# SyncE's order of transfers: the fetch of unit 1 behind the sending of unit 2, and one weights' tile behind all of them

## The edit

SyncE issues the same transfers with the same waits; their order in the program changes, in the pre section and all body sections. Before: fetch 0, fetch 1, (tile 18 of the earlier section,) send 2, tile 9, send 3, fetch 2, fetch 3. After: fetch 0, (tile 18,) send 2, fetch 1, send 3, fetch 2, fetch 3, tile 9. In the pre section there is no tile 18 at this place.

```diff
                 move_v(pre)
                 for n in range(2):
                     move_out(pre, n)
-                for n in range(2):
-                    move_in(pre, n)
+                move_in(pre, 0)
 
                 def first_tiles(sec, n0):
 
                     move_out(sec, 2)
-                    load_stream(c, n0, TILES["pre"] + 9)
+                    move_in(sec, 1)
                     move_out(sec, 3)
                     move_in(sec, 2)
                     move_in(sec, 3)
+                    load_stream(c, n0, TILES["pre"] + 9)
 
                 with sp.Fori(0, BODIES - 1) as g:
                     sec = Section("body", c, g)
...
                     for n in range(2):
                         move_out(sec, n, 4)
-                    for n in range(2):
-                        move_in(sec, n, 4)
+                    move_in(sec, 0, 4)
                     load_stream(c, g * (TILES["body"] // RING), TILES["pre"] + 18)
```

## What the kernel has to compute

```python
xq, xk, xv = ...            # 32 query heads, 8 key/value heads, 128 wide, from one projection
xq, xk = _apply_rope(xq, cos, sin), _apply_rope(xk, cos, sin)
scores = jnp.einsum('bqhd,bkhd->bhqk', xq, xk) * scale
scores = jnp.where(causal, scores, -1e30)
probs = jax.nn.softmax(scores, axis=-1)
out = jnp.einsum('bhqk,bkhd->bqhd', probs, xv).reshape(b, s, N_HEADS * HEAD_DIM)
attn_output = jnp.einsum('bsd,hd->bsh', out, Wo)
x = x + attn_output
```

## Where the time went without the edit

| | |
|---|---|
| Median of 3 runs | 2679.9 us (2677.69 to 2685.8) |
| Profiled execution, its own time | 2682.5 us |
| Its span | 2680.6 us |
| TensorE matmul busy | 2653.0 us, 99% |
| VectorE, ScalarE, GpSimd busy | 1814.2, 1229.9, 505.7 us |
| TensorE waiting for VectorE's `wide` of L1442 (o_lo) | 7.6 us in all, 4 times, longest 2.3 us |
| TensorE waiting for VectorE's `p_t` of L1418 | 5.1 us in all, 8 times |
| ScalarE waiting at L1067 (`moved_hi`) for a fetch | 37.1 us in all, 38 times |
| `turned_rows<-turned`, 512 KB | 56 issues, median 3.0 us to landing |
| `w_raw_sb<-stream`, 512 KB | 369 issues, median 3.8 us to landing |

### Profiler output for the unedited kernel

One profiled execution on the slowest core, in us unless ns is written; L12 is line 12 of the kernel. 1 busy time (PEld: TensorE's weight loads), 2 busy tenths in 40 slices (PEclk: granted clock), 3 DMA queues, 4 the chain that ended last, 5 costly groups with the idle time before them and its releaser, 6 DMA issues.

```text
span 2680.6 us, 40312 instructions
## 1 busy us (share of the span) xinstructions
PE 2653.0 (99%) x12624; PEld 2227.0 (83%) x12624; DVE 1814.2 (68%) x3548; ACT 1229.9 (46%) x2481; POOL 505.7 (19%) x676
## 2 busy tenths in 40 slices
PE   8999999999999999999999999999999999999999
PEld 7987888888888888888888888888888888888887
DVE  4447777777645777777654777777764577777765
ACT  3335545545324555555423544455532455555542
POOL 0003222222002222222100322222200222222210
PEclk9999999999999999999999999999999999999999
DMA  8543444443442444444244344444334244444423
GB/s 281 196 138 126 148 143 134 140 133 121 133 157 95 146 150 140 149 136 140 72 143 150 130 140 152 135 141 133 118 127 158 99 150 149 140 148 137 141 72 134
DMA packets 222754, 373.78 MB, mean 139 GB/s; under 512 B 21297, under 2 KB 137393, under 8 KB 222129
## 3 DMA queue, kind: packets, MB, share of 16 engines
q1 hardware_dynamic: 210976, 343.85, 38.5%
q10 hardware_dynamic: 11664, 28.49, 3.0%
HBM read 306.12 MB, written 67.18 MB: 139 GB/s over the span
## 4 chain that ended last, share of the span: by engine, by line
PE 94%; DVE 2%; DMA 2%; ACT 1%; issue 1%; SPq 0%; DVEq 0%; ACTq 0%
PE mm L684 25%; PE mm L685 25%; PE mm L686 24%; PE ob L684 3%; PE ob L686 3%; PE ob L685 3%; PE ptb L684 2%; PE ptb L685 2%; PE ptb L686 2%; PE sc L694 1%; PE sc L693 1%; DMA turned_rows<-turned 1%; ACT probs L1089 1%; PE ob L689 1%; PE sc L684 1%
## 5 line engine op out<-in xcount | busy, mean ns | idle before, releaser
L684 PE MATMUL mm<-hid,w_sb 128*128 128x512 f32 (+1 forms) x1776 | 691.7, 389 | 8.2 <-DVE hid L1357 8.2
L685 PE MATMUL mm<-hid,w_sb 128*128 128x512 f32 (+1 forms) x1776 | 691.0, 389 | 0.0
L686 PE MATMUL mm<-hid,w_sb 128*128 128x512 f32 (+1 forms) x1776 | 690.8, 389 | 0.0
L1337 DVE TENSOR_TENSOR w_sb<-w_raw_sb,w_sb 128x1024 fp32r<-128x1024 f32 x395 | 548.3, 1391 | 48.9 <-ACT w_sb L1003 42.1
L1003 ACT CAST w_sb<-w_raw_sb 128x1024 fp32r<-128x1024 f32 x395 | 412.7, 1049 | 341.6 <-PE mm L686 305.4
L1315 POOL TENSOR_TENSOR turn<-turn,swap 128x512 f32<-128x512 f32 x160 | 242.6, 1516 | 1350.8 <-DVE swap L1390 1350.8
L684 PE MATMUL mm<-wide,w_sb 128*128 128x512 f32 (+1 forms) x1208 | 461.2, 382 | 0.0
L685 PE MATMUL mm<-wide,w_sb 128*128 128x512 f32 (+1 forms) x1208 | 459.5, 380 | 0.0
L686 PE MATMUL mm<-wide,w_sb 128*128 128x512 f32 (+1 forms) x1208 | 456.9, 378 | 0.0
L1309 POOL TENSOR_SCALAR probs<-probs,rsum 128x128 f32<-128x128 f32 (+1 forms) x512 | 262.9, 532 | 729.0 <-DVE rsum L1485 728.8
L684 PEld LDWEIGHTS mm<-hid,w_sb 128*128 128x128 f32 x1776 | 334.5, 188 | 76.4 <-issue 8.1
(11 more groups left out here) (296 smaller groups left out, 3478.9 us busy)
## 6 DMA issues: line engine op xcount, KB each, us to landing
w_raw_sb<-stream SPq DMA_DIRECT2D x369, 512.0 KB, 3.8
turned_rows<-turned SPq DMA_DIRECT2D x56, 512.0 KB, 3.0
probs<-turned_rows SPq DMA_DIRECT2D x224, 128.0 KB, 2.9
w_raw_sb<-formed SPq DMA_DIRECT2D x36, 512.0 KB, 5.2
turned_rows<-turned SPq DMA_DIRECT2D x56, 256.0 KB, 2.2
probs<-turned_rows SPq DMA_DIRECT2D x224, 64.0 KB, 2.4
acc<-x ACTq DMA_DIRECT2D x4, 2048.0 KB, 8.4
v_rows<-v_raw SPq DMA_DIRECT2D x32, 256.0 KB, 2.0
```

The costliest lines, as they stand in the source:

```text
L684: nc.tensor.matmul(bank, w_hi_ap, x_hi_ap, start=start, stop=False, skip_group_check=True)
L685: nc.tensor.matmul(bank, w_hi_ap, x_lo_ap, start=False, stop=False, skip_group_check=True)
L686: return nc.tensor.matmul(bank, w_lo_ap, x_hi_ap, start=False, stop=stop, skip_group_check=True)
L1337: nc.vector.tensor_tensor(lo, w_raw_sb[:, s, :], f(hi), ALU.subtract).then_inc(w_lo[s], 1)
```

## Expected

TensorE was taken to bound the kernel (busy 99%); 7.6 us of waits plus 1.6 to 3.2 us of clock, with about 1 us perhaps remaining, gave 2679.9 - 9.5 = about 2670.4 us, range 2665 to 2678.

## Timing with the edit

New time over old: 0.9979, so close to no change.

The kernel took 2676.16 us (median of 16 runs, 2673.99 to 2678.57) against 2681.88 us before (16 runs, 2677.69 to 2686.71): ratio 0.9979, 95% interval 0.9972 to 0.9985, so 5.7 us or 0.21% faster. The profiled execution took 2676.12 us, with a span of 2674.2 us.

A forecast was written before the change was run, and what follows sets the result against it.

The forecast's parts named there:

- the gain of over 0.3%: Whole kernel: chance 0.60 of over 0.3% faster, against 0.36 for within 0.3% and 0.04 for slower by over 0.3%.
- where the change acts: First body section of each chunk: TensorE's four idle waits, 7.6 us in all; later body sections never wait for these transfers.
- the clock: After the waits in the chunks' first body sections: 1.6 us of clock regained in one or two of four chunks, 1.6 to 3.2.
- the main cause: Ahead of unit 3's sending: tile 9's issue and 512 KB in shared queues; without it the sending goes 0.7 us earlier.
- The forecast of 4 to 4.5 us for the new landing: Unit 3's sending, still sharing queues with fetch 1: lands after 4 to 4.5 us, not 6.26.
- the wait that the forecast looked at: TensorE's idle 2.1 us at the chain through unit 3: covered, with little over, by fetch 3 ending 2.5 to 3 us earlier.
- the other half of the change: Fetch 1, put between the sendings of units 2 and 3: comes some 0.6 us later and delays ScalarE by under 1.5 us.
- the slack of two attends: ScalarE at fetch 1: its delay of under 1.5 us was claimed to lie inside this slack.
- about 1 us of waits would remain: Of TensorE's 7.6 us of waits plus the clock loss, about 1 us may remain as smaller gaps.
- The sum: Whole kernel: 7.6 us of waits plus 1.6 to 3.2 us of clock, 9 to 11 us; 9.5 us taken off 2679.9 us.
- The side that did not come: Slower ending: fetch 1 late in all 28 sections, TensorE waits 0.3 us each, 8 us, old gaps stay: 2688 us; chance 0.04.

## Afterwards

### Why the prediction was right about the tile and wrong about the fetch

The kernel took 2676.16 us against 2681.88 us, a gain of 5.7 us or 0.21%, where 9.5 us or 0.35% was forecast. The time lies inside the stated range, but the gain of over 0.3%, held the likeliest at 0.60, did not come.

**Right: where the change acts.** The forecast was that nothing moves except in the first body section of each chunk, where TensorE waited 7.6 us in all. The runs agree. From the first waiting scores on, less those four waits, the spans are 2449.8 to 2450.2 us in all five profiles in which the clock never fell after them, for three orders of the transfers.

**Right: the main cause.** The 512 KB weights' tile that was queued ahead of the sending of the last unit made that sending slow, and with it its fetch and TensorE. With the tile alone moved behind the fetches the kernel took 2672.93 us against 2681.78 us (ratio 0.9963), and the waits fell from 7.6 to 1.6 us. With the tile left in its place but cut to 16 KB (the rest of it keeping older weights) it took 2673.52 us (ratio 0.9964), and in the first chunk the sending landed in 3.19 us, not 7.01. The issue of the tile was still there, so the bytes are the cause. The Trainium skill, "DMA: Bandwidth & Descriptors", section "Queues, rings and completion order", says that each engine takes the descriptors of a ring in the order in which they stand. By that rule a sending is served after the tile ahead of it, and the traces agree: it took 6.26 to 7.01 us in the four chunks with the whole tile ahead and 3.19 to 3.30 us with the thin one, and in the second chunk before, the tile landed at 878.63 us and the sending at 879.88 us. The forecast of 4 to 4.5 us for the new landing was too long: with the full change it took 3.20 to 3.87 us in eight chunks of two profiles. The last unit was back 4.8 us earlier in the second chunk, where 2.5 to 3 us were forecast. So the wait that the forecast looked at was more than covered; another one came up behind it.

**Wrong: the other half of the change is not free.** The step that failed was that the fetch of unit 1 may come 0.6 us later, since that lies inside the slack of two attends, and that about 1 us of waits would remain. The fetch did come later, by 0.7 us in the mean of four chunks (ScalarE's cast of the unit began 16.07 us after the chunk's first waiting score matmul, 15.36 before), nearly the size that was forecast. The slack was not there. The forecast had looked at TensorE's first use of unit 1 alone. That use did have room: in the second chunk before, its low parts were ready at 875.65 us and TensorE took them at 878.09 us (VectorE's line, then TensorE's):

```profile
874.96 0.69 DVE L1413 TENSOR_TENSOR probs_low<-probs,p_t 128x512 fp32r<-128x512 f32 x1 [0.49 <-ACT p_t L1067]
```

```profile
878.09 0.39 PE L684 MATMUL ob<-p_t,v_tok 128*128 128x512 f32 x1
```

But ScalarE sat idle for the fetch (1.98 us in the second chunk after), and with it waited what stands behind that cast in the programs of ScalarE and VectorE: the casts and differences of the rotated keys and queries, of two weights' tiles and of units 2 and 3. The chain from the landing at 872.42 us to TensorE at 886.74 us has no room once the tile is gone: in eight chunks of two profiles of the full change TensorE waited for as long as the cast came later than 15.1 us after the score matmul, so each tenth by which the fetch slips is a tenth of waiting. At the old 15.36 us this chain alone would give about 0.26 us a chunk (an estimate from these two figures), 1 us in all, which is the forecast's figure; at 16.07 us it gives 3.8 us, and that was measured.

With the fetch put back, and the tile still moved, the waits were 1.6 us, and the kernel took 2672.93 us; side by side on one chip the two took 2675.04 and 2672.6 us, 2.4 us apart, with 4.2 and 2.7 us of waits. That these waits are over 1 us has another cause: with the fetch in its old place the sending of unit 2 stands behind it, unit 3 comes back about 2 us later than in the full change, and in six of eight chunks the chain runs through that.

**Right in size: the clock.** The forecast was 1.6 us for each fall of TensorE's clock, in one or two of four chunks. In the profiled run before it fell in two and cost 1.5 us each: from the first waiting scores on and without the waits, 2452.9 us remain before and 2449.9 us after.

**The sum.** In the profiled runs 3.8 us of waits and 3.1 us of clock were saved, less 0.5 us by which the part ahead of the first scores took longer; that part is the same in both kernels. The profile gives 6.4 us and the medians 5.7 us, against a forecast of 9.5 us. The starting point was also 2 us low: 2679.9 us from 3 runs, 2681.88 us from 16. Between them these put the forecast 5.8 us under the measured 2676.16 us.

**The side that did not come:** later fetches in all 28 sections, 0.3 us each. No profile shows TensorE waiting in a later body section.

**What stays open:** with the fetch of unit 1 moved and the tile left ahead of the sending, the waits were 7.7 us, as before, but the kernel took 2678.92 us against 2681.78 us (ratio 0.9988, 0.9979 to 0.9997). In the profiled run one fall of the clock fewer gives about 1.5 us and a shorter part ahead of the first scores 1.9 us. Why the clock should fall less often in this order isn't known, and so it isn't excluded that the exchange by itself gains something.

### What to carry to other kernels

In one queue, a transfer that has time to spare should not stand ahead of one that someone waits for: 512 KB ahead of a sending about doubled its time to land (6.3 to 7.0 us, not 3.2 to 3.3), although its issue took only 0.4 us. Before moving a transfer later, follow what stands behind its first use in the programs of the other engines to the end, not just the next use by the bottleneck engine; here 0.7 us of delay cost about 0.55 us of waiting in each chunk (3.8 us in all, not 1.6) although that next use had over 2 us of slack. Where two transfers of one change are moved, look at each alone: the better half gave 8.9 us, both together 5.7 us.

### What the runs showed of the hardware that wasn't expected

- A short idle stretch costs TensorE more than itself, but not reliably. The granted clock went to 0.50, which is 1.2 of 2.4 GHz, for some matmuls after waits of 2.28, 2.08 and 3.01 us, at about 1.5 us lost each (1.4 us for the last). After waits of 2.04, 1.72 and 1.72 us, and all shorter ones, it held. It also held after waits of 2.28 and 2.47 us at about 60 us of two other profiles, so the length of the wait alone doesn't decide it. TensorE's line in the kernel after, where the granted clock is 1.00 from 60.4 to 64 us:

```profile
60.43 0.41 PE L683 MATMUL mm<-hid,w_sb 128*128 128x384 f32 x1 [2.28 <-DVE hid L1356]
```

- A weights' tile's subtraction on VectorE takes 1.21 us by itself and 2.31 us where it meets GpSimd's addition of 1.67 us. In the kernel after, the second chunk's chain passes through two of the 2.31 us kind, so their length helps to leave that chain without room. The timelines of VectorE and then of GpSimd show it:

```profile
870.88 1.21 DVE L1336 TENSOR_TENSOR w_sb<-w_raw_sb,w_sb 128x1024 fp32r<-128x1024 f32 x1
...
876.63 2.31 DVE L1336 TENSOR_TENSOR w_sb<-w_raw_sb,w_sb 128x1024 fp32r<-128x1024 f32 x1
...
882.57 2.31 DVE L1336 TENSOR_TENSOR w_sb<-w_raw_sb,w_sb 128x1024 fp32r<-128x1024 f32 x1
```

```profile
876.19 1.67 POOL L1314 TENSOR_TENSOR turn<-turn,swap 128x512 f32<-128x512 f32 x1 [5.78 <-DVE swap L1389]
882.12 1.67 POOL L1314 TENSOR_TENSOR turn<-turn,swap 128x512 f32<-128x512 f32 x1 [4.26 <-DVE swap L1389]
```

Both subtractions of 2.31 us end 1.1 us after GpSimd's addition ends (878.94 after 877.86, 884.88 after 883.79). The Trainium skill, "SBUF — State Buffer", section "SBUF: two separate sides", says that the two engines share one pair of ports, which a VectorE operation with two SBUF inputs and a GpSimd operation that reads SBUF can only hold one at a time. By that rule the subtraction waits for the addition and then runs its 1.2 us; the trace agrees to 0.1 us.
